# Cross-attention on one core: where VectorE subtracts the last keys' low halves of the tiles that are transposed by DMA

## The chip, the core and the metric

The kernel runs on one core of a Trainium2 chip. The metric is the device time in microseconds (us) of one execution, over several runs. The engines are TensorE (PE: matmuls and transposes; PEld is its weight load), VectorE (DVE), ScalarE (ACT), GpSimd (POOL) and SyncE (SP), which only issues DMAs here. Each engine works through its own queue in order and waits on semaphores for the others.

## What is computed

Cross-attention of 8 batches with 100 queries, 1444 keys, 16 heads and width 128, then a residual and a layer norm, all in fp32:

```python
qh = (q @ W_qs).reshape(B, Lq, N_HEAD, K_DIM)
kh = (k @ W_ks).reshape(B, k.shape[1], N_HEAD, K_DIM)
vh = (v @ W_vs).reshape(B, v.shape[1], N_HEAD, V_DIM)
attn = softmax(einsum('bqhd,bkhd->bhqk', qh, kh) / 8)
out = einsum('bhqk,bkhd->bqhd', attn, vh).reshape(B, Lq, N_HEAD * V_DIM)
x = out @ fc_w + fc_b + residual
return (x - mu) * rsqrt(var + 1e-5) * ln_g + ln_b
```

## The kernel before

The weights are merged first, so that a head needs only its merged queries, the context itself as keys and values, and a merged output matrix. The 16 × 100 = 1600 rows (head and query) of a batch are cut into 13 tiles of 128 rows (the last has 64). A **step** `t` (0 to 12) of batch `b` handles one tile on every engine: each engine has its own loop `body(b, kind)` over the steps, and the order of the lines in it is the order of its queue. `kind` is 0 for batch 0, then 1, 2, 3, then 4 for batches 4 to 6 and 5 (LAST) for batch 7. The tiles form groups 0–2, 3–5, 6–8 and 9–12.

Fp32 products are made of halves: a value is split into a high half (rounded) and a low half (the value less the high half), and three matmuls give one product. In a step TensorE makes the scores of the next tile (L698 to L700, three chunks of up to 512 keys into a ring of five PSUM banks), VectorE their maxima (`mx`, L1077, and `neg_max`, L1081), ScalarE the exponentials (`weights`, L949, L954). The weights of the step's own tile must be transposed, to have keys on the partitions:

- most tiles go through TensorE (L828, L830) into two PSUM banks `tbank`. ScalarE rounds each chunk to `wt_hi` (L1044), VectorE subtracts to `wt_lo` (L1217, function `low_half`), and for the last 36 keys once more (L1221). TensorE reuses a `tbank` when its low half is done.
- the first tile of a group (t = 0, 3, 6, 9; none at t = 0 in batch 0) goes by DMA, in four parts of three slots. GpSimd separates the 16-bit halves of the words (`halve`, L604, into `joined`), SyncE issues transposing DMAs (L499, into `turned`), GpSimd joins them again (`join`, L612, into `joined`). The high halves are then made by VectorE (`high_part`, L1229) two steps later, and by ScalarE (L1035) three steps later for the parts 2 and 3 (in step 12 VectorE makes those too). GpSimd makes the low halves (`low_part`, L620).

The last 36 keys (1444 = 11 × 128 + 36) stand three times below one another in slot 11: the copy on partitions 64 to 99 holds the low half, so that a single matmul (L910, against `ctx_rest`) gives all three products. For a tile that went by DMA this low half is written by **the small subtraction L1264** (36×128, both inputs and the output in SBUF), three steps after the tile's own, so in steps 3, 6, 9 and 12. It waits for `high_done` of part 3. It signals `dma_rest_done`, for which two wait: GpSimd, ahead of the `halve` of part 3 of the next tile by DMA (it overwrites `joined3`), and TensorE, ahead of slot 11 in the product of the group.

The **product** of a group with the context (L906 to L910, into the bank `pv`) runs during the steps of the next group. VectorE multiplies it by the reciprocal sums to `attended` (L1117, L1121) at the first step of the group after that, and TensorE projects it (L917). The reciprocals (L1191, L1193) are made on VectorE in a group's first step, for the group before, and in the very last step after the low halves. They reach all partitions by two DMAs: `recip_line` (L453) and `recip_rows` (L462).

**Side work** fills the steps (`SIDES`): transposing the next batch's context (`ctxT`, L706; high half L978 on ScalarE, low half L1105 on VectorE), in steps 6, 8 and 10, and projecting the later batches' queries (`Q`, L725 to L727; high L970, low L1087, both into `stage`, which SyncE stores to DRAM), in steps of batches 0 to 3 only. TensorE does a step's side work at its end, ScalarE too, and VectorE makes its low half in the following step (`step_before`). Side work takes banks of the ring like the scores: five entries later TensorE needs the bank again, and waits until its reader is done.

Of the kernel before, what the change touches and what calls it, by code (L numbers as in the profile page):

```python
# [72 lines left out]
def cross_attention(nc, x, ctx, w_q, w_k, w_v, fc_w, fc_b, ln_g, ln_b, out):  # L73
# [4 lines left out]
    TILES = -(-ROWS // P)  # L78
# [35 lines left out]
    def by_dma(kind):  # L114
        return [group.start for group in GROUPS if kind or group.start]
# [41 lines left out]
    def step_entries(kind, t):  # L157
# [14 lines left out]
    LATE = {(0, 0): ("q", 1), (0, 1): ("A", 4), (0, 2): ("A", 5), (1, 0): ("q", 2), (1, 1): ("wvT", 0),  # L172
            (1, 2): ("wvT", 1), (2, 0): ("q", 3), (2, 1): ("M", 0), (2, 2): ("X", 0)}
    LATE_STEPS = GROUPS[0].stop
# [39 lines left out]
    with ExitStack() as stack:  # L214
# [859 lines left out]
        def _(dve):  # L1074
# [21 lines left out]
            def q_low(src, n):  # L1096
                part = slice(QB * n, QB * n + QB)
                dve.wait_ge(q_hi_done, n + 1)
                dve.tensor_tensor(q_lo[:, part], src[:, 0:QB], q_hi[:, part].bitcast(F32), ALU.subtract)\
                   .then_inc(q_lo_done, 1)  # L1100
# [40 lines left out]
            def start(e):  # L1141
                src = banks[first_bank[e]]
                if e[0] == "q":
                    q_low(src, e[1])
                elif e[0] == "X":
                    xT_low(src, e[1])
                elif e[0] == "ctxT":
                    ctxT_low(src, 0, e[1])
                elif e[0] == "s":
                    chunk_maximum(src, 0, 0, e[2])  # L1150
                    if e[2] == CHUNKS - 1:
                        tile_maximum(0, 0)
                elif e not in BY_ACT:
                    copy_start(e, src)
# [32 lines left out]
            def reciprocals(b, g):  # L1187

                tiles = slice(GROUPS[g].start, GROUPS[g].stop)
                dve.wait_ge(exp_done, b * NC + CHUNKS * GROUPS[g].stop)  # L1190
                dve.tensor_reduce(total[:, tiles], row_sum[:, tiles, :], AX.X, ALU.add).then_inc(total_ready, 1)  # L1191
                dve.wait_ge(total_ready, b * NG + g + 1)
                dve.reciprocal(recip[:, tiles], total[:, tiles]).then_inc(recip_ready, 1)  # L1193

            def body(b, kind):
                first, last = kind == 0, kind == LAST
                for t in range(TILES):
                    g = group_of(t)
                    r = rows(t)
                    at = P * (t - GROUPS[g].start)  # L1200

                    def next_maximum(c):
                        if last and t == TILES - 1:
                            return
                        tile, bb = (0, b + 1) if t == TILES - 1 else (t + 1, b)
                        chunk_maximum(bank(("s", t + 1, c), kind), bb, tile, c)
                        if c == CHUNKS - 1:
                            tile_maximum(bb, tile)

                    def low_half(c):  # L1210
                        if t in by_dma(kind):
                            return
                        k = turn(kind, t, c)
                        n = len(full_slots(c))
                        part = slice(CS * c, CS * c + n)
                        dve.wait_ge(wt_hi_done, turned(b, kind, k + 1))
                        done = dve.tensor_tensor(wt_lo[g % 2][:, part, at:at + r], tbank[k % TBANKS][:, 0:n, 0:r],  # L1217
                                                 wt_hi[g % 2][:, part, at:at + r].bitcast(F32), ALU.subtract)
                        if n < CS:
                            both = wt_hi[g % 2][LOW, FULL, at:at + r]  # L1220
                            done = dve.tensor_tensor(both, tbank[k % TBANKS][LOW, n, 0:r], both.bitcast(F32),  # L1221
                                                     ALU.subtract)
                        done.then_inc(wt_lo_done, 1)

                    def high_part(tile, p):

                        n, of = dma_tile(b, kind, tile), group_of(tile)
                        dve.wait_ge(joined_done, n * PARTS + (p + 1))
                        dve.tensor_scalar(wt_hi[of % 2][:, PS * p:PS * p + PS, 0:P], joined[p][:, :, :], 1.0, None,  # L1229
                                          ALU.mult).then_inc(dma_hi_done if p < 2 else dma_late_hi_done, 1)  # L1230

                    if t == GROUPS[g].start:
                        if first and g == 2:

                            dve.wait_ge(A_lo_done, 4)
                        if g > 1:
                            attend(b, g - 2)
                        elif not first:
                            attend(b - 1, g + NG - 2)


                    if t - 2 in by_dma(kind):
                        high_part(t - 2, 0)
                        high_part(t - 2, 1)
                    if t == TILES - 1:
                        high_part(GROUPS[g].start, 2)
                        high_part(GROUPS[g].start, 3)

                    next_maximum(0)
                    if t == PROJ_STEP + 2 and not first:  # L1250
                        variance(b - 1, b)
                    low_half(0)
                    next_maximum(1)
                    if first and t < LATE_STEPS:
                        start(LATE[t, 0])
                    next_maximum(2)
                    if t == GROUPS[g].start and (g or not first):
                        reciprocals(*((b, g - 1) if g else (b - 1, NG - 1)))
                    if t - 3 in by_dma(kind):

                        n, there = dma_tile(b, kind, t - 3), group_of(t - 3)
                        dve.wait_ge(*high_done(n, PARTS - 1))
                        both = wt_hi[there % 2][LOW, FULL, 0:P]
                        dve.tensor_tensor(both, joined[PARTS - 1][LOW, PS - 1, :], both.bitcast(F32), ALU.subtract)\  # L1264
                           .then_inc(dma_rest_done, 1)
                    low_half(1)
                    if first and t < LATE_STEPS:
                        start(LATE[t, 1])
                    step_before(b, t - 1, kind) if t else step_before(b - 1, TILES - 1, kind - 1) if kind == 1 else None
                    low_half(2)  # L1270
                    if first and t < LATE_STEPS:
                        start(LATE[t, CHUNKS - 1])
                    if last and t == TILES - 1:
                        reciprocals(b, g)
# [42 lines left out]
```

## Time and profile before

| | us |
|---|---|
| median of 3 runs | 608.29 |
| lowest and highest | 608.04, 608.59 |
| the profiled execution | 608.3 |
| its span, first to last instruction | 606.4 |

| engine | busy us | share |
|---|---|---|
| TensorE matmul | 590.7 | 97% |
| TensorE weight load | 521.4 | 86% |
| VectorE | 480.4 | 79% |
| ScalarE | 406.4 | 67% |
| GpSimd | 410.1 | 68% |

The granted TensorE clock is full in all 40 slices. A row of the waits names who waited, for whom, the time in all, how often, and the longest. A row of the timeline has start, duration, engine, line, operation, output and inputs, count, and in brackets the idle time ahead of it with what ended it. Ends of matmuls are modelled, so one matmul's end lies behind the next one's start.

### The profile page before, as it was taken

The page shows a single profiled execution, that of the slowest core. Times are in us where ns is not written, and L with a number is a line of the kernel's source. Part 1 is how long each engine was busy: PE and PEld are TensorE (multiplying, and loading weights), DVE is VectorE, ACT ScalarE, POOL GpSimd, SP SyncE. Part 2 cuts the span into 40 slices and gives each one's busy share as a digit, 9 for nine tenths or more (in the row PEclk, how much of TensorE's full clock was granted, in tenths as well). Part 3 has the DMA queues.
Part 4 walks back from the last instruction along what each step waited for, and adds up shares of the span by engine and source line. Part 5 has one row for each costly group of instructions (what it writes and reads, how often), then busy time and mean ns, then how long its engine had stood idle before and what let it go on. Part 6 is the DMA issues. An engine that isn't in the chain of part 4 may idle for free.

```text
span 606.4 us, 10894 instructions
## 1 busy us (share of the span) xinstructions
PE 590.7 (97%) x3498; PEld 521.4 (86%) x3498; DVE 480.4 (79%) x1044; ACT 406.4 (67%) x1082; POOL 410.1 (68%) x468
## 2 busy tenths in 40 slices
PE   8999999999999999999999999999999999999997
PEld 8788878898889898898978988789888988889886
DVE  4768987878878789777897688887887688886884
ACT  3767776667767577666767577665776677666771
POOL 5186546976688665876758777596658866597770
PEclk9999999999999999999999999999999999999999
DMA  6124667756546754477544334435323453221241
GB/s 190 38 54 117 141 147 147 189 159 109 133 96 135 162 130 95 98 138 178 124 64 102 107 91 93 81 84 131 94 67 71 95 142 88 60 70 39 66 67 46
DMA packets 152267, 64.19 MB, mean 106 GB/s; under 512 B 135495, under 2 KB 149523, under 8 KB 152211
## 3 DMA queue, kind: packets, MB, share of 16 engines
q1 hardware_dynamic: 151922, 62.51, 46.0%
q10 hardware_dynamic: 288, 0.98, 0.5%
q8 instruction: 29, 0.48, 0.4%
q14 instruction: 28, 0.22, 0.1%
HBM read 27.15 MB, written 11.93 MB: 64 GB/s over the span
## 4 chain that ended last, share of the span: by engine, by line
PE 73%; DVE 20%; ACT 5%; issue 2%; ACTq 0%; DVEq 0%
PE tbank L828 11%; PE ring L698 8%; PE pv L906 8%; PE pv L908 8%; PE pv L907 8%; PE ring L699 8%; PE ring L700 8%; DVE mx L1077 7%; DVE wt_lo L1217 6%; PE ring L917 5%; ACT wt_hi L1044 2%; ACT weights L949 2%; DVE wt_hi L1229 1%; PE ring L706 1%; DVE ctxT_lo L1105 1%
## 5 line engine op out<-in xcount | busy, mean ns | idle before, releaser
L1077 DVE TENSOR_REDUCE mx<-ring 128x1 f32<-128x512 f32 (+1 forms) x309 | 192.5, 653 | 70.0 <-PE ring L700 69.0
L949 ACT ACTIVATE weights<-ring,neg_max 128x512 f32<-128x512 f32 (+1 forms) x309 | 200.8, 661 | 44.7 <-DVE neg_max L1081 43.9
L1044 ACT ACTIVATE wt_hi<-tbank 128x512 fp32r<-128x512 f32 (+1 forms) x219 | 126.3, 577 | 129.5 <-PE tbank L828 86.4
L612 POOL COPY joined<-turned 128x768 uint16<-128x768 uint16 x124 | 126.8, 1062 | 62.6 <-DMA turned<-joined 62.5
L1217 DVE TENSOR_TENSOR wt_lo<-tbank,wt_hi 128x512 fp32r<-128x512 f32 (+3 forms) x219 | 131.6, 613 | 27.0 <-ACT wt_hi L1044 26.6
L620 POOL TENSOR_TENSOR wt_lo<-joined,wt_hi 128x384 fp32r<-128x384 f32 x124 | 114.4, 944 | 45.6 <-DVE wt_hi L1229 31.7
L698 PE MATMUL ring<-ctxT_hi,q_hi 128*128 128x512 f32 (+1 forms) x309 | 133.4, 432 | 1.9 <-DVE stage L1087 1.5
L604 POOL COPY joined<-weights 128x768 uint16<-128x768 uint16 x124 | 100.3, 836 | 50.4 <-ACT weights L949 45.3
L828 PEld LDWEIGHTS tbank<-ident,weights 128*128 128x128 f32 (+1 forms) x803 | 94.6, 140 | 40.6 <-issue 16.9
L828 PE MATMUL tbank<-ident,weights 128*128 128x128 f32 (+1 forms) x803 | 124.8, 271 | 3.6 <-DVE wt_lo L1217 3.1
L906 PE MATMUL pv<-wt_hi,ctx_hi 128*128 128x384 f32 (+1 forms) x341 | 124.0, 364 | 1.0 <-DVE attended L1117 1.0
L699 PE MATMUL ring<-ctxT_lo,q_hi 128*128 128x512 f32 (+1 forms) x309 | 117.9, 382 | 0.0
L908 PE MATMUL pv<-wt_lo,ctx_hi 128*128 128x384 f32 (+1 forms) x341 | 117.6, 345 | 0.0
L907 PE MATMUL pv<-wt_hi,ctx_lo 128*128 128x384 f32 (+1 forms) x341 | 117.5, 345 | 0.0
L700 PE MATMUL ring<-ctxT_hi,q_lo 128*128 128x512 f32 (+1 forms) x309 | 117.3, 380 | 0.0
L906 PEld LDWEIGHTS pv<-wt_hi,ctx_hi 128*128 128x128 f32 x341 | 64.1, 188 | 4.0 <-issue 2.2
L698 PEld LDWEIGHTS ring<-ctxT_hi,q_hi 128*128 128x128 f32 x309 | 58.3, 189 | 9.5 <-DVE stage L1087 2.3
L700 PEld LDWEIGHTS ring<-ctxT_hi,q_lo 128*128 128x128 f32 x309 | 58.0, 188 | 9.4
L907 PEld LDWEIGHTS pv<-wt_hi,ctx_lo 128*128 128x128 f32 x341 | 64.3, 189 | 1.1
L908 PEld LDWEIGHTS pv<-wt_lo,ctx_hi 128*128 128x128 f32 x341 | 64.0, 188 | 1.3
L949 ACT ACTIVATION_READ_ACCUMULATOR weights<-ring,neg_max 128x1 f32 x309 | 62.6, 203 | 0.0
L699 PEld LDWEIGHTS ring<-ctxT_lo,q_hi 128*128 128x128 f32 x309 | 58.7, 190 | 2.7
(133 smaller groups left out, 610.1 us busy)
## 6 DMA issues: line engine op xcount, KB each, us to landing
q_hi<-q_store_hi SPq DMA_DIRECT2D x28, 200.0 KB, 2.5
q_lo<-q_store_lo SPq DMA_DIRECT2D x28, 200.0 KB, 2.7
ctx_in<-in_ctx_dram SPq DMA_DIRECT2D x7, 704.0 KB
recip_rows<-recip_line SPq DMA_DIRECT2D x24, 192.0 KB, 3.7
q_store_hi<-stage SPq DMA_DIRECT2D x16, 200.0 KB, 2.7
q_store_lo<-stage SPq DMA_DIRECT2D x16, 200.0 KB, 3.7
q_store_hi<-stage SPq DMA_DIRECT2D x16, 150.0 KB, 2.6
q_store_lo<-stage SPq DMA_DIRECT2D x16, 150.0 KB, 3.5
```

The source lines that it names most:

```text
L612: pool.tensor_copy(words.rearrange("p (k h) -> p h k", h=2), source[:, :, :].rearrange("p (h s) r -> p h (s r)", h=2)).then_inc(joined_don ...
L698: pe.matmul(o, q_hi[:, lhs], ctxT_hi[:, parity, keys], start=True, stop=False)
L699: pe.matmul(o, q_hi[:, lhs], ctxT_lo[:, parity, keys], start=False, stop=False)
L700: pe.matmul(o, q_lo[:, lhs], ctxT_hi[:, parity, keys], start=False, stop=True).then_inc(scores_ready, 1)
L828: done = pe.transpose(dst[:, i, 0:r], weights[0:r, t % 2, keys_of(s)], ident[0:r, 0:r])
L906: pe.matmul(pv[:, 0:w], ctx_hi[:, s, :], hi, start=(s == 0), stop=False)
L907: pe.matmul(pv[:, 0:w], ctx_lo[:, s, :], hi, start=False, stop=False)
L908: done = pe.matmul(pv[:, 0:w], ctx_hi[:, s, :], lo, start=False, stop=False)
L949: done = act.activation(weights[:, t % 2, START[c]:START[c] + WIDTH[c]], src[:, 0:WIDTH[c]], ACT.Exp, bias=neg_max[:, t:t + 1], accum_out= ...
L1044: act.activation(wt_hi[g % 2][:, CS * c:CS * c + CS, at:at + r], tbank[k % TBANKS][:, :, 0:r], ACT.Copy).then_inc(wt_hi_done, 1)
L1077: dve.tensor_reduce(mx[:, t, c:c + 1], src[:, 0:WIDTH[c]], AX.X, ALU.max).then_inc(chunk_max, 1)
L1217: done = dve.tensor_tensor(wt_lo[g % 2][:, part, at:at + r], tbank[k % TBANKS][:, 0:n, 0:r], wt_hi[g % 2][:, part, at:at + r].bitcast(F32) ...
```

## The change

In VectorE's loop the block with the small subtraction moves from ahead of the second low half to behind the third. It thus stands behind `low_half(1)`, the side work `step_before(...)` and `low_half(2)`. Nothing else is altered. `low_half` does nothing in steps 0, 3, 6 and 9 (but for step 0 of batch 0), whose tile goes by DMA.

```diff
                     if t == GROUPS[g].start and (g or not first):
                         reciprocals(*((b, g - 1) if g else (b - 1, NG - 1)))
+                    low_half(1)
+                    if first and t < LATE_STEPS:
+                        start(LATE[t, 1])
+                    step_before(b, t - 1, kind) if t else step_before(b - 1, TILES - 1, kind - 1) if kind == 1 else None
+                    low_half(2)
                     if t - 3 in by_dma(kind):
 
                         n, there = dma_tile(b, kind, t - 3), group_of(t - 3)
...
                         dve.tensor_tensor(both, joined[PARTS - 1][LOW, PS - 1, :], both.bitcast(F32), ALU.subtract)\
                            .then_inc(dma_rest_done, 1)
-                    low_half(1)
-                    if first and t < LATE_STEPS:
-                        start(LATE[t, 1])
-                    step_before(b, t - 1, kind) if t else step_before(b - 1, TILES - 1, kind - 1) if kind == 1 else None
-                    low_half(2)
                     if first and t < LATE_STEPS:
                         start(LATE[t, CHUNKS - 1])
```

The order of the other engines' instructions stays the same. On VectorE, in step 6 of batch 1 (the `stage` is the low half of step 5's queries; the line of the small subtraction is L1269 after the change):

```order
 L1191 TENSOR_REDUCE total<-row_sum 128x3
 L1193 RECIPROCAL recip<-total 128x3
-L1264 TENSOR_TENSOR wt_hi1<-joined3,wt_hi1 36x128
 L1087 TENSOR_TENSOR stage_57<-ring3,stage_57 128x400
+L1269 TENSOR_TENSOR wt_hi1<-joined3,wt_hi1 36x128
 L1077 TENSOR_REDUCE mx<-ring3 128x1
```

The small subtraction and the side work have changed places.

On VectorE, in step 9 of batch 0, where step 8 left two pieces of side work (the next batch's context and one head's queries):

```order
 L1191 TENSOR_REDUCE total<-row_sum 128x3
 L1193 RECIPROCAL recip<-total 128x3
-L1264 TENSOR_TENSOR wt_hi0<-joined3,wt_hi0 36x128
 L1105 TENSOR_TENSOR ctxT_lo<-ring3,ctxT_hi 128x512
 L1087 TENSOR_TENSOR stage_57<-ring0,stage_57 128x300
+L1269 TENSOR_TENSOR wt_hi0<-joined3,wt_hi0 36x128
 L1077 TENSOR_REDUCE mx<-ring2 128x1
```

It has gone behind both.

On VectorE, from step 12 of batch 1 into step 0 of batch 2 (`attended` is the first instruction of the new batch's step 0; there is no side work here, and batches 2 to 6 read alike):

```order
 L1081 TENSOR_REDUCE neg_max<-mx 128x1
-L1264 TENSOR_TENSOR wt_hi1<-joined3,wt_hi1 36x128
 L1217 TENSOR_TENSOR wt_lo1<-tbank1,wt_hi1 128x4x64
 L1217 TENSOR_TENSOR wt_lo1<-tbank0,wt_hi1 128x3x64
 L1221 TENSOR_TENSOR wt_hi1<-tbank0,wt_hi1 36x64
+L1269 TENSOR_TENSOR wt_hi1<-joined3,wt_hi1 36x128
 L1117 TENSOR_TENSOR attended_49<-pv,recip_rows 128x384
```

It has gone behind the second and third low halves, and stands directly ahead of `attended`.

## Rows read from the trace of the kernel before

**Rows 1.** The page's busy line, and two rows of the waits.

```profile
PE 590.7 (97%) x3498; PEld 521.4 (86%) x3498; DVE 480.4 (79%) x1044; ACT 406.4 (67%) x1082; POOL 410.1 (68%) x468
...
POOL joined L604 <- DVE wt_hi L1264: 4.9, 15, 0.4
...
PE ring L698 <- DVE stage L1087: 1.5, 3, 0.5
```

**Rows 2.** The instructions of L1264: count, least/median/most ns, first and last start.

```profile
L1264 DVE TENSOR_TENSOR wt_hi<-joined,wt_hi x31: 287/326/944, 57.0 to 590.7; 36x128 fp32r<-36x128 f32 x31
```

**Rows 3.** Timeline, batch 1, step 6.

```profile
135.44 0.82 POOL L604 COPY joined<-weights 128x768 uint16<-128x768 uint16 x1
...
135.83 0.58 DVE L1264 TENSOR_TENSOR wt_hi<-joined,wt_hi 36x128 fp32r<-36x128 f32 x1
...
136.44 0.57 DVE L1087 TENSOR_TENSOR stage<-ring,stage 128x400 fp32r<-128x400 f32 x1
...
137.07 0.49 PE L698 MATMUL ring<-ctxT_hi,q_hi 128*128 128x512 f32 x1 [0.51 <-DVE stage L1087]
...
138.56 0.60 ACT L1044 ACTIVATE wt_hi<-tbank 128x512 fp32r<-128x512 f32 x1 [0.26 <-PE tbank L828]
```

**Rows 4.** Timeline, batch 0, step 6.

```profile
56.95 0.80 DVE L1264 TENSOR_TENSOR wt_hi<-joined,wt_hi 36x128 fp32r<-36x128 f32 x1
...
57.59 0.34 PE L908 MATMUL pv<-wt_lo,ctx_hi 128*128 128x384 f32 x1
57.79 0.85 DVE L1087 TENSOR_TENSOR stage<-ring,stage 128x300 fp32r<-128x300 f32 x2
...
58.31 0.66 PE L706 MATMUL ring<-ident,ctx_in 128*128 128x128 f32 x4 [0.39 <-DVE stage L1087]
...
60.62 0.60 ACT L1044 ACTIVATE wt_hi<-tbank 128x512 fp32r<-128x512 f32 x1 [0.70 <-PE tbank L828]
```

**Rows 5.** Timeline, batch 0, step 9.

```profile
74.69 0.94 DVE L1264 TENSOR_TENSOR wt_hi<-joined,wt_hi 36x128 fp32r<-36x128 f32 x1
...
75.13 0.34 PE L907 MATMUL pv<-wt_hi,ctx_lo 128*128 128x384 f32 x1
...
75.31 0.34 PE L908 MATMUL pv<-wt_lo,ctx_hi 128*128 128x384 f32 x1
...
75.67 0.69 DVE L1105 TENSOR_TENSOR ctxT_lo<-ring,ctxT_hi 128x512 fp32r<-128x512 f32 x1
...
76.41 0.41 PE L725 MATMUL ring<-xT_hi,A_hi 128*128 128x300 f32 x1 [0.77 <-DVE ctxT_lo L1105]
...
78.75 0.60 ACT L1044 ACTIVATE wt_hi<-tbank 128x512 fp32r<-128x512 f32 x1 [0.78 <-PE tbank L828]
```

**Rows 6.** Timeline, from batch 4's step 12 into batch 5's steps 0 and 1.

```profile
385.26 3.14 POOL L604 COPY joined<-weights 128x768 uint16<-128x768 uint16 x4 [1.91 <-ACT weights L949]
...
385.70 0.68 DVE L1117 TENSOR_TENSOR attended<-pv,recip_rows 128x384 f32<-128x384 f32 x1
...
391.25 0.60 ACT L1044 ACTIVATE wt_hi<-tbank 128x512 fp32r<-128x512 f32 x1 [0.58 <-PE tbank L828]
```

**Rows 7.** Timeline, ScalarE, batch 7, step 1.

```profile
531.33 0.60 ACT L1044 ACTIVATE wt_hi<-tbank 128x512 fp32r<-128x512 f32 x1 [0.39 <-PE tbank L828]
```

**Rows 8.** Timeline, TensorE, batch 0, step 12.

```profile
95.09 0.41 PE L725 MATMUL ring<-xT_hi,A_hi 128*128 128x300 f32 x1 [0.17 <-DVE stage L1087]
```

**Rows 9.** The tail: timeline, and the landing of the last `recip_rows`.

```profile
596.72 0.32 SPq L462 DMA_DIRECT2D recip_rows<-recip_line  x1
...
599.93 0.84 DVE L1117 TENSOR_TENSOR attended<-ring,recip_rows 128x384 f32<-128x384 f32 x1 [3.23 <-PE ring L910]
...
DMA to landing us min/median/max: 3.0/3.0/3.0
```

**Rows 10.** Timeline, batch 1, step 3.

```profile
115.69 1.76 POOL L620 TENSOR_TENSOR wt_lo<-joined,wt_hi 128x384 fp32r<-128x384 f32 x2
...
116.17 0.67 DVE L1264 TENSOR_TENSOR wt_hi<-joined,wt_hi 36x128 fp32r<-36x128 f32 x1
```

## The prediction

> **What bounds the kernel now.** I read the busy shares first: TensorE is busy 97% of a span of 606.4 us, so a change pays only where it takes one of TensorE's few idle spells away. Next the waits: three of those spells, 1.5 us together, are one pattern, a first score matmul (L698) that waits for VectorE's `stage` (L1087). In the same view GpSimd waits 15 times, 4.9 us in all, for the small subtraction L1264 that this change moves [rows 1]. It runs 31 times, 287 ns at the least, 326 at the median, 944 at the most [rows 2]. Then I read the timeline around the places where VectorE releases TensorE, for what ran just ahead of the releasing instruction, and what ScalarE did next.
>
> **Why the moved instruction is long at some places.** In batch 1, step 6, it starts at 135.83 while GpSimd's copy (135.44, 0.82) runs. It ends at 136.41, 0.15 after that copy's end at 136.26, and takes 0.58 instead of 0.29 [rows 3]. In step 9 of batch 0 it takes 0.94 [rows 5]. So at its old place it is dear: it waits for GpSimd's running instruction, and all of VectorE's queue behind it waits too. The Trainium skill ("SBUF — State Buffer", section "Who interferes with whom") has this as a rule: a VectorE instruction with two SBUF inputs and a GpSimd instruction that reads SBUF exclude each other, and the first to start keeps the port for its whole length. The row agrees (0.58 against 0.29). For this change the rule cuts both ways, since the new place in step 12 has GpSimd copies beside it, and the old one has none.
>
> **Steps 6 and 9 (t = 3, 6, 9): side work gets ahead.** There is no low half in these steps, so the instruction swaps places with the side work alone. The side work's high half always stands ahead of the last keys' high half on ScalarE, so it can't come too late for the new order.
> - Batches 1, 2 and 3, step 6 [rows 3]. `stage` starts at 136.44 and TensorE at 137.07, after 0.51 of idle. In the new order `stage` starts at 135.83, 0.61 sooner, and TensorE's wait is gone. But what is late next is ScalarE: its three exponentials began on a maximum that the change doesn't touch, `ctxT_hi` follows them, and ahead of its next `wt_hi` (138.56) it was idle for only 0.26. TensorE's transposes two chunks later wait for the low half of that `wt_hi`. So of 0.61 about 0.26 is kept, three times: **0.78**. Bounds: 0 if ScalarE gives nothing, 1.83 if all passes.
> - Batch 0, step 6 [rows 4]. `stage` moves from 57.79 to 56.95. TensorE's L706 started 0.52 after `stage` did, which makes 57.47 possible, but its own L908 started at 57.59 and neighbouring matmuls start 0.18 apart [rows 5], so 57.77. It starts at 58.31 now: **0.54** gained. ScalarE was idle 0.70 ahead of its next `wt_hi` (60.62), which is more, so it passes. Lower bound 0.39, the idle printed.
> - Batch 0, step 9 [rows 5]. `ctxT_lo` moves from 75.67 to 74.69. L725 started 0.74 after it, so 75.43 is possible, and 75.49 after TensorE's own last matmul (75.31 + 0.18), against 76.41 now: **0.92** gained, since ScalarE is idle for 0.78 ahead of its next `wt_hi`, and ahead of that for its own side work, which waits for this very L725 and comes sooner with it. Lower bound 0.77.
> - Everywhere else in these steps (all step 3s, step 9 of batches 1 to 6) nobody on TensorE waits for the side work: **0**, and batches 4 to 7 have no side work in steps 3 and 6, so nothing moves there at all.
>
> **What moves the other way there.** GpSimd's copy of the fourth part waits for the small subtraction, then come its transposing DMA and the joins. It is handed over one side instruction later but 0.3 shorter: in [rows 3], 135.83 + 0.57 + 0.03 + 0.29 = 136.72 against 136.41, so 0.3 later, and 0.5 at most in batch 0. GpSimd's joins wait for transposed parts anyway, and the join's consumers on VectorE come two steps later; I take **0**. On SyncE the stores of `stage` stand between the second and third transposing DMA, and they come sooner.
>
> **Step 12 (t = 12): two low halves and side work get ahead.** The instruction now stands last in the step, right ahead of `attended` of the next one. Between its old and new place VectorE was never idle, so `attended` would start at its old time, if the moved instruction again took 0.29. But GpSimd has by then begun four copies in a row: in batch 4 they start at 385.26, and the instruction would start at 385.70 − 0.32 = 385.38 [rows 6]. It waits for the first copy's end (3.14/4 = 0.79, so 386.05), ends 0.15 later at 386.20, and `attended` starts at 386.22 instead of 385.70: **0.52 later, in each of seven batches**. The three maxima behind it and ScalarE's exponentials are late by as much. What covers it: ScalarE was idle 0.58 ahead of its next `wt_hi` (391.25), and TensorE isn't short of anything until then. Cover 0.58 against 0.52: free, barely. At the last such place the cover is 0.39 [rows 7], so **0.13** is lost. If the cover were gone everywhere, 7 × 0.52 = 3.6 would be the price. By the Trainium skill's rule of the port (same page and section) this delay is due; with no such lock it would be nil and the sum 0.13 better. In batch 0 a wait of 0.17 for `stage` in this step [rows 8] also goes; I leave it out of the sum and in the range (it may be 0.3).
>
> **The tail.** In the last batch the moved instruction stands ahead of the last reciprocals, which get 0.32 later (0.29 and the gap behind it). They go through two DMAs. The second is issued at 596.72 and lands 3.0 later, at 599.72; `attended` starts at 599.93, when TensorE is done [rows 9]. With 0.32 more it lands at 600.04, and some 0.05 passes before VectorE starts (as 0.06 do from `stage`'s end at 137.01 to TensorE's start [rows 3]): 600.09, **0.16** lost at the very end. Bounds 0.1 and 0.32.
>
> **Sum.** 0.78 + 0.54 + 0.92 = 2.24 gained, 0.13 + 0.16 = 0.29 lost: 1.95. With half of the 0.3 that is left out in step 12 of batch 0, 2.1. The profiled execution took 608.3 us, 1.9 more than its span of 606.4, and the median of the runs is 608.29, so the same sum holds for both: **606.2 us**, 0.35% less.
>
> **The rivals.**
> - *All of the 0.61 passes in batches 1 to 3, and the tail is free.* For it: TensorE is the engine at 97%. Against it: the 0.26 of ScalarE. It gives 0.54 + 0.92 + 1.83 + 0.3 = 3.6, so 604.7.
> - *Given back.* The waits move to the next release: TensorE runs ahead by 0.5 and meets a bank or a transpose that isn't free. Lower bounds 0.39 + 0.77 gained, 0.13 + 0.32 lost: 0.7, so 607.6. It is within the noise bound below.
> - *Nothing hangs on the order*, as the waits I read belong to another releaser that came nearly as late: 608.2 to 608.5.
> - *Slower, through step 12.* `attended`, and with it the maxima, ScalarE and then TensorE, is late by more than ScalarE's idle of about 0.57. The point from which it decides is that figure. If the instruction can't slip in between two GpSimd instructions that follow without a gap, but has to wait for a second copy, the delay is 0.52 + 0.79 = 1.31, and 0.74 of it is uncovered: 7 × 0.74 = 5.2 lost against 2.1 gained, 611.4. Against it: in step 3 of batch 1 it started at 116.17 within a pair of GpSimd instructions that began at 115.69 and took 1.76, and ended at 116.84, in the middle of what the pair took [rows 10]. So one gets in between two.
>
> **How the numbers follow.** The forecast (605.6 to 607.0) has 0.58, the larger gain (604.5 to 605.6) 0.14, given back (607.0 to 607.8) 0.12, nothing 0.09, slower through step 12 0.07. A measurement of this kernel can tell about 0.2%, 1.2 us, from no change. The first two cases, 0.72, and a little of the third are faster by more than that, within it lie the rest of the third and the fourth, 0.20, and slower is the last, less its mild forms: 0.06. A range from 604.8 to 607.8 leaves out the last two cases and the far end of the second, about 0.18.
>
> **What would show it.** Right: in step 6 of batches 1 to 3 and in steps 6 and 9 of batch 0 TensorE's wait for `stage` or `ctxT_lo` is gone, ScalarE's idle ahead of the next `wt_hi` has shrunk from 0.26 to nil, the moved instruction takes 0.29 in step 6 and some 0.8 in step 12, and `attended` at the batch's start is late by 0.5 against the scores while TensorE's waits don't grow. Wrong: a new wait of TensorE's for `wt_lo` or `attended` in steps 0 and 1, a gain of 0.6 rather than 0.26 per batch, or a last `attended` that starts with the pv matmuls' end as before. What would make the number wrong is above all a GpSimd that reaches its copies at another moment, since step 12's price hangs on 0.12 us (385.38 against 385.26).

## The result, and the profile after

| | before | changed |
|---|---|---|
| median of six runs, us | 608.14 | 605.06 |
| ratio, 95% interval | | 0.9943 [0.9931, 0.9955] |
| span of the profiled execution | 606.4 | 603.0 |

The ratio is taken from fast runs alone: it leaves out one run of the changed kernel, of 1161.8 us, and one of "in all others only" below, of 3284.06, which the printed medians count (without them 604.98 and 608.32). By the ratio, which is not the quotient of the two medians, the changed kernel is 0.57% faster, 3.5 us; by the medians it is 3.1 us.

The forecast was 606.2 (2.1 us, 0.35% less). The direction held, but the gain is 1.0 to 1.4 us larger than its sum. The median lies just inside the range (604.8 to 607.8), and 0.9943 × 608.14 = 604.7 just outside it.

The waits of the whole execution after the change, with those that answer to [rows 1]:

```profile
POOL joined L604 <- DVE wt_hi L1269: 5.2, 12, 0.6
...
PE tbank L828 <- DVE wt_lo L1217: 3.7, 13, 0.3
...
PE ring L725 <- DVE ctxT_lo L1105: 0.6, 1, 0.6
```

The last two of them in the kernel before:

```profile
PE tbank L828 <- DVE wt_lo L1217: 3.1, 10, 0.3
...
PE ring L725 <- DVE ctxT_lo L1105: 1.4, 2, 0.8
```

TensorE no longer waits for a `stage` anywhere: the row of L698 on L1087 of [rows 1] is gone. Of L725's two waits for `ctxT_lo` the one of step 9 is gone. In their place TensorE waits three more times (13 against 10) for a low half. GpSimd waits for the small subtraction about as long as before. Its instructions, to be held against [rows 2]:

```profile
L1269 DVE TENSOR_TENSOR wt_hi<-joined,wt_hi x31: 281/290/646, 57.4 to 590.1; 36x128 fp32r<-36x128 f32 x31
```

**Where the 3.1 us come from.** The two executions have the same instructions, so I took the start of every tile's `neg_max` (104 of them) in both and looked at how the distance grows. Two pairs of them, batch 1, tiles 7 and 8, before the change and then after it:

```profile
135.36 0.16 DVE L1081 TENSOR_REDUCE neg_max<-mx 128x1 f32<-128x3 f32 x1
...
141.02 0.16 DVE L1081 TENSOR_REDUCE neg_max<-mx 128x1 f32<-128x3 f32 x1
```

```profile
133.06 0.15 DVE L1081 TENSOR_REDUCE neg_max<-mx 128x1 f32<-128x3 f32 x1
...
138.33 0.16 DVE L1081 TENSOR_REDUCE neg_max<-mx 128x1 f32<-128x3 f32 x1
```

The distance is 135.36 − 133.06 = 2.30 ahead of the place and 141.02 − 138.33 = 2.69 behind it, so it gave 0.39. Done for all tiles:

| place | distance gained, us | the prediction's term |
|---|---|---|
| batch 0, step 6 | 0.62 | 0.54 |
| batch 0, step 9 | 1.07 | 0.92 |
| batch 0, step 12, into batch 1 | 0.24 | left out, 0.15 of it added |
| batches 1, 2, 3, step 6 | 0.39, 0.41, 0.39 | 0.26 each |
| steps 0 of batches 2, 3, 7 | 0.15 to 0.19, given back one step later | −0.13 at batch 7 |
| every other step of 104 | 0.05 at most | 0 |
| the tail | 0 | −0.16 |

The gains sum to 3.1, the difference of the medians; small steps of 0.05 or less take back 0.1 in all. Another 0.32 lies ahead of the very first maximum, where the code is the same: the start of an execution varies by that and more, and it is why the spans are 3.4 apart.

Batch 1, step 6, after (to be held against [rows 3]):

```profile
133.13 0.82 POOL L604 COPY joined<-weights 128x768 uint16<-128x768 uint16 x1
...
133.41 0.54 DVE L1087 TENSOR_TENSOR stage<-ring,stage 128x400 fp32r<-128x400 f32 x1
...
133.99 0.29 DVE L1269 TENSOR_TENSOR wt_hi<-joined,wt_hi 36x128 fp32r<-36x128 f32 x1
134.01 0.49 PE L698 MATMUL ring<-ctxT_hi,q_hi 128*128 128x512 f32 x1
...
135.38 0.61 ACT L978 ACTIVATE ctxT_hi<-ring 128x512 fp32r<-128x512 f32 x1
...
135.85 0.62 ACT L1044 ACTIVATE wt_hi<-tbank 128x512 fp32r<-128x512 f32 x1
...
137.34 0.41 PE L828 MATMUL tbank<-ident,weights 128*128 128x128 f32 x2 [0.24 <-DVE wt_lo L1217]
```

`stage` runs beside GpSimd's copy without being held (0.54), the small subtraction comes when the copy is over (0.29), and L698 no longer waits. TensorE is 0.76 ahead here (137.07 − 134.01 = 3.06, less 2.30), and gives half back at 137.34, in the wait for `wt_lo`. ScalarE's `wt_hi` follows `ctxT_hi` without idle time.

From batch 4's step 12 into batch 5, after (against [rows 6]):

```profile
380.75 0.16 DVE L1081 TENSOR_REDUCE neg_max<-mx 128x1 f32<-128x3 f32 x1
380.82 0.68 DVE L1217 TENSOR_TENSOR wt_lo<-tbank,wt_hi 128x256 fp32r<-128x256 f32 x2
381.52 0.23 DVE L1221 TENSOR_TENSOR wt_hi<-tbank,wt_hi 36x64 fp32r<-36x64 f32 x1
381.67 0.28 DVE L1269 TENSOR_TENSOR wt_hi<-joined,wt_hi 36x128 fp32r<-36x128 f32 x1
...
381.78 1.61 POOL L604 COPY joined<-weights 128x768 uint16<-128x768 uint16 x2 [1.92 <-ACT weights L949]
...
381.98 0.68 DVE L1117 TENSOR_TENSOR attended<-pv,recip_rows 128x384 f32<-128x384 f32 x1
```

The small subtraction starts 0.11 before GpSimd's first copy, not 0.12 after it. So it isn't held, and `attended` is not late: 0.52 was expected. At the ends of batches 1 to 6 it is the same (0.28 each). Only at the end of batch 0 does it start within a copy, and take 0.33.

### The profile page after: what moved, and what is told of

It is laid out like the page before. It is cut to its first block, busy times and chain, and to the rows that moved or that the text cites. A ratio compares the mean times of both kernels' runs of the same rounds, so it can differ in the third digit from the quotient of the medians.

```text
span 603.0 us, 10894 instructions
## 1 busy us (share of the span) xinstructions
PE 589.5 (98%) x3498; PEld 520.7 (86%) x3498; DVE 475.6 (79%) x1044; ACT 405.4 (67%) x1082; POOL 409.6 (68%) x468
## 4 chain that ended last, share of the span: by engine, by line
PE 71%; DVE 18%; ACT 6%; issue 2%; DMA 2%; POOL 1%; SPq 0%; DVEq 0%; ACTq 0%
PE tbank L828 11%; PE pv L906 8%; PE pv L908 8%; PE pv L907 8%; PE ring L698 8%; PE ring L699 7%; PE ring L700 7%; DVE mx L1077 6%; DVE wt_lo L1217 6%; PE ring L917 5%; ACT weights L949 3%; ACT wt_hi L1044 2%; DMA turned<-joined 2%; DVE wt_hi L1229 1%; PE ring L739 1%
## 5 line engine op out<-in xcount | busy, mean ns | idle before, releaser
L698 PE MATMUL ring<-ctxT_hi,q_hi 128*128 128x512 f32 (+1 forms) x309 | 133.4, 432 | 0.3 <-ACT weights L949 0.3
L698 PEld LDWEIGHTS ring<-ctxT_hi,q_hi 128*128 128x128 f32 x309 | 58.3, 189 | 7.5 <-ACT weights L949 1.6
```

Of the source, the lines that this page charges most:

```text
L698: pe.matmul(o, q_hi[:, lhs], ctxT_hi[:, parity, keys], start=True, stop=False)
```

## The experiments

The theory: the gain arises only at the five places (batch 0, steps 6 and 9; batches 1 to 3, step 6) where TensorE waited for side work behind the small subtraction, and a little in step 12 of batch 0. In batches 1 to 3 ScalarE cuts it. The first rival: it arises wherever the instruction no longer waits for GpSimd (the port). The second: the whole lead passes to TensorE everywhere. The distances below are found as above, against the kernel before unless said otherwise.

| run | median | before, beside it | ratio, 95% interval |
|---|---|---|---|
| new place in batch 0 only | 606.11 | 608.18 | 0.9969 [0.9957, 0.9980] |
| in step 6 of batches 1 to 3 only | 607.15 | 608.18 | 0.9979 [0.9970, 0.9988] |
| in all others only | 608.39 | 608.18 | 1.0000 [0.9991, 1.0009] |
| in step 12 only | 608.08 | 608.40 | 0.9994 [0.9986, 1.0003] |
| old place, one-input copy | 607.82 | 608.18 | 0.9993 [0.9983, 1.0002] |
| old place, maximum as a copy | 605.55 | 607.88 | 0.9967 [0.9954, 0.9980] |
| changed, spare instruction | 604.79 | 608.40 | 0.9947 [0.9933, 0.9960] |
| changed, reciprocals later too | 604.65 | 608.40 | 0.9944 [0.9932, 0.9956] |
| changed, ScalarE's side work later | 602.99 | 608.40 | 0.9914 [0.9900, 0.9927] |
| ScalarE's side work later alone | 606.90 | 607.88 | 0.9982 [0.9973, 0.9990] |
| both, late high halves later | 604.72 | 607.88 | 0.9949 [0.9935, 0.9963] |
| the same, step 12 at the old place | 612.12 | 608.01 | 1.0071 [1.0057, 1.0085] |

### The change in parts

In each of the first four runs the small subtraction stands at its new place where `late` is true, and elsewhere at its old one:

```diff
-                    if t - 3 in by_dma(kind):
+                    late = first
+                    if t - 3 in by_dma(kind) and not late:
+                        small_low()
                     low_half(1)
...
                     low_half(2)
+                    if t - 3 in by_dma(kind) and late:
+                        small_low()
```

*Batch 0 only.*

> Only batch 0 has the small subtraction at its new place (steps 6, 9, 12); batches 1 to 7 keep the old order. Side-work theory (the gain arises only where TensorE waits for VectorE's side work behind the small subtraction): the changed kernel's maxima come earlier by 0.62 us from step 6 on, 1.07 more from step 9, 0.24 more from step 12, and nothing after it: 1.9 us in all, 606.2 against 608.1. Port theory (the gain arises wherever the instruction no longer waits for a GpSimd instruction, and is the 4 us less of VectorE busy time): batch 0 holds 2 of the 18 or so long ones, so about 0.4 us.

Measured: 2.1 us less; the distance grows by 0.61, 1.07 and 0.4 at the three places and by nothing else (later it shrinks by 0.3, in steps of 0.05 or less). As expected of the side-work theory, not of the port's.

*Step 6 of batches 1 to 3 only* (`late = kind in (1, 2, 3) and t == 6`).

> Only step 6 of batches 1, 2 and 3 has the new order. Side-work theory: 0.39 us at each of the three places, 1.2 us in all, 606.9. My prediction's figure was 0.26 each, 0.8 in all. If all that VectorE hands on earlier (0.61 each) passed, 1.8. Port theory: 3 of 18 long ones, 0.6.

Measured: 1.0 us less, and 0.38, 0.41 and 0.40 in the trace. So the prediction's 0.26 was short by a third, and "all passes" is out. The same trace loses 0.51 at the end of batch 0, where nothing was altered. A single step of one trace can thus vary by half a microsecond at that place, and what is read there (0.24 above) is less sure than the five others, which came out alike in every run.

*Everything else* (`late = not first and not (kind in (1, 2, 3) and t == 6)`).

> The complement: batch 0 and step 6 of batches 1 to 3 keep the old order, everything else has the new one (step 3, step 9 and step 12 of batches 1 to 7). Side-work theory: no one on TensorE waits there, 0.0 (607.9 to 608.3), and the maxima of all steps keep their distance to those of before within 0.05 us, but for step 0 of a batch, which is 0.2 early and gives it back in step 1. Port theory: most of the gain, 2 us or more. The slower rival of the prediction (step 12 delays the attended product by 0.52): up to 0.3 to 0.5 slower.

Measured: 1.0000. The distance stays between 0.77 and 0.91 from batch 1 to the end, but for step 0 of batches 2, 3 and 7, which give their 0.16 to 0.20 back. In step 3 of batches 1 to 3 the instruction got short (0.57 to 0.67 before, 0.29 here), and it was worth nothing, since nobody waited there; in most of the steps 9 it is held longer than before (0.47 to 0.51 for 0.29 to 0.39), and that cost nothing. This falsifies the port theory as a statement about all places. But its price of 2 us here was set too high: over all the places that this run moves the holds shrink by only 0.7 us.

*Step 12 only* (`late = t == TILES - 1`).

> Only step 12 of each batch has the new order. From the trace of the changed kernel: batch 0's step 12 gives 0.24 (a wait of TensorE's for the stage is gone), the other batches nothing, and the tail loses 0 to 0.16. So 0.1 to 0.25 gained, 607.9 to 608.0. By the prediction's term the attended product would be 0.52 late in seven batches and 0.3 be lost in all. The small subtraction should take 0.28 to 0.33, since it starts 0.1 ahead of GpSimd's first copy.

Measured: 0.9994, a gain of 0.3 us that its interval doesn't tell from none. In the trace batch 0's step 12 gives 0.34 net, of which 0.25 is lost again near the end of batch 1, where the order is the old one; the other batch ends give nothing. The price that I had put on step 12 doesn't exist in this kernel.

### What the old place cost: the instruction, or its wait for GpSimd

*A copy with one input* in place of the small subtraction, at the old place:

```diff
-                        dve.tensor_tensor(both, joined[PARTS - 1][LOW, PS - 1, :], both.bitcast(F32), ALU.subtract)\
+                        dve.tensor_scalar(both, joined[PARTS - 1][LOW, PS - 1, :], 1.0, None, ALU.mult)\
```

> Old order, but the small subtraction is replaced by a copy of its first input to the same place (one SBUF input; the last keys' low halves of these tiles are thus left as the whole weights). It takes away the wait for GpSimd's running instruction and leaves the place. If that wait is the larger part of what the old place cost, the instruction takes 0.2 to 0.3 at every place, and most of the gain appears without any move: about 0.5 in step 6 and 0.7 in step 9 of batch 0, 0.3 to 0.39 in step 6 of batches 1 to 3, so 2.1 to 2.4 us, 605.8 to 606.0. If the place is what costs, and the wait hardly, it gives under 1 us, 607.3 or more.

Measured: 0.9993. My expectation failed because the run didn't take the wait away. Step 9 of batch 0 in its timeline:

```profile
73.94 0.82 POOL L604 COPY joined<-weights 128x768 uint16<-128x768 uint16 x1
73.96 0.89 DVE L1264 TENSOR_SCALAR wt_hi<-joined 36x128 fp32r<-36x128 f32 x1
```

An fp32 copy with a single SBUF input is held too: 0.89, until 0.09 after GpSimd's end. It became 0.05 to 0.09 shorter at the five places and gave 0.04 to 0.10 at each. So the run decides nothing about the wait, and was repeated in another form.

*A maximum over one element as the copy*:

```diff
-                        dve.tensor_tensor(both, joined[PARTS - 1][LOW, PS - 1, :], both.bitcast(F32), ALU.subtract)\
+                        dve.tensor_reduce(both, joined[PARTS - 1][LOW, PS - 1, :].rearrange("p (r a) -> p r a", a=1), AX.X, ALU.max)\
```

> Old order, and the small subtraction replaced by a maximum over one element, which copies the joined weights (one input; the last keys' low halves of these tiles are thus left as the whole weights). The one-input copy of the run before still took 0.71, 0.89 and 0.52 beside GpSimd's copy, so it didn't take the wait away; the maxima elsewhere in the trace never lengthen. If this one takes 0.25 to 0.3 at all places: step 6 of batch 0 gains 0.45 to 0.55, step 9 0.6 to 0.7, step 6 of batches 1 to 3 0.25 to 0.35 each, so 1.8 to 2.3 us, 605.9 to 606.4. The wait is then two thirds of what the old place cost, and the instruction's own 0.29 the rest. If the place costs, not the wait: less than 1 us.

Measured: 2.3 us less. The instruction, and step 9 of batch 0:

```profile
L1264 DVE TENSOR_REDUCE wt_hi<-joined x31: 282/283/284, 56.1 to 587.9; 36x128 fp32r<-36x128 f32 x31
```

```profile
73.31 1.59 POOL L604 COPY joined<-weights 128x768 uint16<-128x768 uint16 x2
73.33 0.28 DVE L1264 TENSOR_REDUCE wt_hi<-joined 36x128 fp32r<-36x128 f32 x1
```

Same place, same bytes, no hold: all 31 take 282 to 284 ns, even this one, wholly inside a GpSimd copy. The distances are 0.53 and 0.68 in batch 0 and 0.29, 0.31, 0.26 in batches 1 to 3, so 2.07 of the 2.88 us that the move gives at these five places. So taking away the wait for GpSimd alone, with the place kept, is worth about 70% of what the move is worth. It is not 70% of what VectorE loses at the old place: in batches 1 to 3 the instruction took 0.58, half of it the wait, but ScalarE cuts the move's gain there (below). Wait and length count only where TensorE waits for what is queued behind.

This agrees with the Trainium skill ("SBUF — State Buffer", section "Who interferes with whom"): a two-input `tensor_tensor` contends with GpSimd's reads, a `tensor_scalar` may through its 2-port mode, a `tensor_reduce` never does on trn2. The rows here show 0.94, 0.89 and 0.28 for the three at one place.

### What cuts the gain in batches 1 to 3

*A spare instruction ahead of the side work*, in the changed kernel:

```diff
+                    if (first and t in (6, 9)) or (kind in (1, 2, 3) and t == 6):
+                        dve.tensor_reduce(spare[:, :], mx[:, 0, :], AX.X, ALU.max)
```

> The changed kernel with one short spare instruction on VectorE (a 128x3 maximum, 0.15 us, 0.17 with its gap) ahead of the side work, in steps 6 and 9 of batch 0 and in step 6 of batches 1, 2 and 3. ScalarE theory (in batches 1 to 3 TensorE's gain is cut by ScalarE, which leaves about 0.35 of slack on TensorE's side; in batch 0 it isn't cut): 0 lost in batches 1 to 3, where the maxima of tile 8 keep their 0.39, and about 0.17 lost at each place of batch 0 less what TensorE has of slack there (in the changed kernel it doesn't wait there, by 0.1 or so): 0.1 to 0.3 in all. Rival (TensorE's wait is the limit everywhere): 0.17 at each of five places, 0.8 in all.

Measured: 604.79, no slower than the changed kernel (ratio 0.9947 against 0.9943). The distances are 0.64 and 1.05 in batch 0 and 0.38, 0.40, 0.39 in batches 1 to 3. So TensorE isn't waiting for VectorE at any of the five places any more. For batch 0 I had expected 0.1 to 0.3; there too TensorE has more slack than 0.17.

*ScalarE's side work of step 6 behind the first high half of step 7*, in the changed kernel:

```diff
                         if t not in by_dma(kind):
...
                                            tbank[k % TBANKS][:, :, 0:r], ACT.Copy).then_inc(wt_hi_done, 1)
+                        if t == 7 and c == 0:
+                            side(b, 6, kind)
...
-                    side(b, t, kind)
+                    if t != 6:
+                        side(b, t, kind)
```

> The changed kernel, and on ScalarE the side work of step 6 (the high half of the next context, 0.61 us, and in batch 0 of a stage) goes behind the first high half of step 7. ScalarE theory: in batches 1 to 3 the first high half of step 7 is no longer held up, so the rest of VectorE's 0.61 to 0.7 passes: up to 0.3 more at each, and in batches 4 to 6, where ScalarE has the same order, 0.1 to 0.4 more at each. 0.5 to 2 us less than the changed kernel, 603.1 to 604.6. If ScalarE was not the limit: no change, or slower, since VectorE gets the low half of the context later.

Measured: 602.99, another 2.1 us less than the changed kernel and the fastest of all. Batch 1, steps 6 and 7:

```profile
135.80 0.60 ACT L1044 ACTIVATE wt_hi<-tbank 128x512 fp32r<-128x512 f32 x1
...
136.30 0.59 ACT L978 ACTIVATE ctxT_hi<-ring 128x512 fp32r<-128x512 f32 x1
...
137.27 0.52 PE L828 MATMUL tbank<-ident,weights 128*128 128x128 f32 x3
```

The transposes at 137.27 no longer wait for the low half. The distances at these places are 0.74, 0.78 and 0.77 against the kernel before, where the change alone gave 0.39 to 0.41, and batches 4 to 6 give 0.45 each, where the change gives nothing. So ScalarE was the limit.

*The same edit on the kernel before.*

> The kernel before (old place of the small subtraction), with ScalarE's side work of step 6 behind the first high half of step 7. Theory of two limits in a row: in batches 1 to 3 VectorE's late stage is the limit before, so nothing is gained there, or 0.1 at most; in batches 4 to 6 there is no such stage, ScalarE is the limit, and 0.45 each is gained: 1.3 to 1.4 us in all, 606.8 to 607.0. If both changes added up independently, batches 1 to 3 would give 0.37 each here too: 2.5 us, 605.8.

Measured: 606.90, 1.0 us less. Batches 4, 5 and 6 give 0.45, 0.45 and 0.43, and batches 1, 2 and 3 nothing (under 0.08). In those, VectorE's late `stage` is the first limit and ScalarE's order the second: freeing the second alone is worth 0, the first alone 0.4, both 0.76.

*The reciprocals behind the side work too*, in the changed kernel (the two lines move down to the small subtraction).

> The changed kernel with the two reciprocal instructions (0.35 us with gaps) also behind the side work. In the changed kernel TensorE no longer waits for the side work in batch 0 and is held by ScalarE in batches 1 to 3, so by the side-work theory nothing is left to gain there: 605.0, within 0.3 of the changed kernel. If VectorE's release were still the limit, up to 0.35 at each of five places, 1.7.

Measured: ratio 0.9944 against 0.9943, nothing, as expected. The distances at the five places are those of the change (0.61, 1.06, 0.38, 0.40, 0.39). VectorE's order isn't what the five places wait for any more.

### The hold in step 12: it exists, and the changed kernel misses it by 0.11 us

*The late high halves of step 12 behind the first low half*, on the fastest kernel:

```diff
-                    if t == TILES - 1:
-                        high_part(GROUPS[g].start, 2)
-                        high_part(GROUPS[g].start, 3)
                     next_maximum(0)
...
                     low_half(0)
+                    if t == TILES - 1:
+                        high_part(GROUPS[g].start, 2)
+                        high_part(GROUPS[g].start, 3)
```

> The changed kernel with ScalarE's side work of step 6 behind the first high half of step 7 (603.0 so far), and in step 12 VectorE's two late high halves (1.01 us) behind the first low half and not ahead of the first maximum. In step 12 TensorE waits 0.32 to 0.34 for that low half in batches 1 to 5. Expected: these waits go, 0.3 to 0.5 at each of five to seven places, 1.5 to 3 us, 600 to 601.5. Against it: GpSimd's last low halves and its copies for the next batch start a microsecond later; if the transposing DMAs were short of slack, nothing is gained.

Measured: 604.72, slower than the fastest kernel. Nearly all of TensorE's waits for that low half are gone (0.2 us in all for 2.2), but against the fastest kernel only two of seven batch ends gain (0.46 and 0.51), three give nothing, and the ends of batches 0 and 1 lose 1.0 and 3.5. Why three give nothing wasn't settled. The reason of the loss stands in its timeline at batch 1's end:

```profile
165.18 1.29 POOL L631 TENSOR_TENSOR x_in<-x_in,rows_in 100x512 f32<-100x512 f32 x1
...
165.95 2.97 DVE L1271 TENSOR_TENSOR wt_hi<-joined,wt_hi 36x128 fp32r<-36x128 f32 x1
...
166.42 2.35 POOL L604 COPY joined<-weights 128x768 uint16<-128x768 uint16 x3
...
169.08 0.83 POOL L604 COPY joined<-weights 128x768 uint16<-128x768 uint16 x1 [0.30 <-DVE wt_hi L1271]
...
169.76 0.45 PE L906 MATMUL pv<-wt_hi,ctx_hi 128*128 128x448 f32 x1 [2.22 <-DVE attended L1120]
```

The small subtraction begins in the middle of a GpSimd instruction and takes 2.97 us: until 0.15 after the end of a run of four instructions. It got in only when GpSimd itself stopped, at the copy of the fourth part, which waits for it. TensorE then waits 2.22. At batch 0's end the small subtraction takes 2.22 too, until the end of three copies.

*The small subtraction of step 12 back at its old place*, with the rest of that kernel kept:

> The kernel of the run before (ScalarE's side work of step 6 later, the late high halves of step 12 later), with the small subtraction of step 12 back at its old place, ahead of the second low half. There the small subtraction had stretched to 2.97 and 2.22 us at two batch ends, since it began within a run of GpSimd instructions, and 1.2 and 3.4 us were lost at the two batch starts behind it. If that stretch is the whole loss, these losses go (at the old place it starts 1 us sooner, ahead of GpSimd's four copies, and waits for one instruction at most, 0.3 to 0.8) and the gain of 0.2 to 0.3 per batch start remains: 600 to 602. If the late high halves themselves cost it (GpSimd's low parts and copies coming later), it stays at 604 to 605.

Measured: 612.12, the slowest of all. My expectation (one instruction's wait at most) is refuted:

```profile
91.71 1.28 POOL L631 TENSOR_TENSOR x_in<-x_in,rows_in 100x512 f32<-100x512 f32 x1
91.75 3.69 DVE L1266 TENSOR_TENSOR wt_hi<-joined,wt_hi 36x128 fp32r<-36x128 f32 x1
92.94 2.36 POOL L604 COPY joined<-weights 128x768 uint16<-128x768 uint16 x3
```

It begins 0.04 after GpSimd and is held for the whole run, 3.69 us; at the end of batch 1 it is 3.70. The distance to the fastest kernel falls by 5.4 and 4.2 us in the steps behind these two, which is all of the loss and more; at two of the other batch ends this kernel gains 0.5, at three nothing.

The loss is larger than the hold, because TensorE's clock falls after it. TensorE's first matmul behind the wait, and the granted clock (PEclk) in two stretches of 3.4 us:

```profile
96.33 0.48 PE L725 MATMUL ring<-xT_hi,A_hi 128*128 128x300 f32 x1 [3.71 <-DVE stage L1090]
```

```profile
core 0: us, PE busy (x) PEld busy (x) DVE busy (x) ACT busy (x) POOL busy (x), PEclk, DMA share, GB/s
96.50:99.90 3.40, 3.40 (x11) 3.02 (x12) 1.85 (x5) 0.79 (x2) 0.00 (x0) 0.50 0.76 187
99.90:103.30 3.40, 3.40 (x18) 3.06 (x17) 2.50 (x8) 1.54 (x6) 0.00 (x0) 1.00 1.10 228
```

TensorE idles for 3.71 us and starts again at 96.33. From 96.5 on the granted clock is 0.50 (1.2 GHz) for 3.4 us, while TensorE is busy throughout, then full again (2.4 GHz). By an estimate from these rows, 3.4 us at half clock do 1.7 us less of work: 3.71 + 1.7 = 5.4, the fall of the distance. The same happens behind batch 1's end, here (from 175.0) and in the run before (from 171.3, after the wait of 2.22). In the kernel before and in the changed one the clock is full in all 40 slices, so this plays no part in the change itself.

## Why the prediction was right or wrong, point by point

- **What bounds the kernel, and where it gives.** Right: the places are those that I named, and all others but batch 0's step 12 give nothing (the complement at 1.0000).
- **Why the old place is dear.** Right, now measured: the wait for GpSimd alone is worth 2.07 us at the five places, of the 2.88 that the move gives there.
- **Batches 1 to 3, "of 0.61 about 0.26 is kept".** The mechanism held (freeing ScalarE gives the rest), the size did not: 0.39 to 0.41, so 1.19 for 0.78. This is the term of the sum that was mis-sized most. The term was taken from ScalarE's printed idle time. But back-to-back instructions of ScalarE overlap: after the change `ctxT_hi` runs from 135.38 to 135.99 and the next starts at 135.85, 0.14 earlier than the end. The cover was the 0.26 of idle and those 0.14. VectorE's lead was underrated as well, 136.44 − 2.30 − 133.41 = 0.73 for 0.61, but ScalarE cuts it.
- **Batch 0, steps 6 and 9.** 0.62 and 1.07 for 0.54 and 0.92. My terms counted the start of TensorE's first matmul, and that came where I had put it. But what follows a wait is longer too: the four transposes that waited took 0.66 before [rows 4] and L725 took 0.41 [rows 5]; without the wait they take 0.60 and 0.30:

```profile
57.44 0.60 PE L706 MATMUL ring<-ident,ctx_in 128*128 128x128 f32 x4
```

```profile
74.54 0.30 PE L725 MATMUL ring<-xT_hi,A_hi 128*128 128x300 f32 x1
```

In these two rows a wait costs its idle time and about 0.1 behind it. This is argued from them, not tested by itself.
- **Step 12, "0.52 later, in each of seven batches", and the 0.13 at batch 7.** This is the step that failed. The instruction isn't late there, but ahead of GpSimd, since the row of VectorE got shorter by more than I allowed: from `neg_max` to `attended` 385.70 − 384.23 = 1.47 before and 381.98 − 380.75 = 1.23 after. VectorE's row before:

```profile
384.23 0.16 DVE L1081 TENSOR_REDUCE neg_max<-mx 128x1 f32<-128x3 f32 x1
384.41 0.29 DVE L1264 TENSOR_TENSOR wt_hi<-joined,wt_hi 36x128 fp32r<-36x128 f32 x1
384.73 0.69 DVE L1217 TENSOR_TENSOR wt_lo<-tbank,wt_hi 128x256 fp32r<-128x256 f32 x2
385.44 0.23 DVE L1221 TENSOR_TENSOR wt_hi<-tbank,wt_hi 36x64 fp32r<-36x64 f32 x1
```

The 0.24 lie in the joints. Before, the small subtraction started some 0.03 after `neg_max`'s end, the low half 0.03 after the small subtraction's, and `attended` 0.03 after L1221's. After, the low half starts about 0.08 before `neg_max`'s end, the small subtraction 0.08 before L1221's, and `attended` 0.03 after the small subtraction's. I had kept the old joints. So its start was not 0.12 behind GpSimd's copy but 0.11 ahead. With a margin of a tenth of a microsecond, that it went well is luck. The fine margin was named in the prediction's last lines, but no chance had been given to its working in the kernel's favour.
- **Batch 0, step 12**, left out of the sum "and in the range": 0.24, and 0.3 to 0.5 in the other runs with the new order there. TensorE's wait for `stage` is gone, so it is right in kind; the size isn't sure. Two runs give 0.25 and 0.53 of it back within the next batch, and the run on step 6 alone lost 0.51 at this place without any change to it.
- **The tail, −0.16.** It didn't come: the last `attended` starts 0.48 after the start of the last pv matmul, as before, which I had named as a sign of being wrong. `recip_line` is issued at 590.82, which is 0.2 later than before if both are counted from the last pv matmul, but its data landed sooner, so that `recip_rows` could be issued at 592.97, 2.15 after it, where before 2.77 passed. A single landing varies by more than the term (those of `recip_line` take 1.6 to 6.8 us in the kernel before).
- **The sum.** 1.19 + 0.62 + 1.07 + 0.24 = 3.12, where I had 2.24 + 0.15 − 0.29 = 2.1. Of the difference of 1.0, 0.41 is batches 1 to 3, 0.29 the losses that didn't come, 0.23 what follows the waits in batch 0, and 0.09 batch 0's step 12.
- **The rivals.** "All passes" is refuted by the run on step 6 alone and by ScalarE's. "Given back" and "nothing hangs on the order" are out. "Slower, through step 12" has a mechanism that exists, but not in this kernel: two other kernels show holds of 2.2 to 3.7 us. Its price was put together otherwise than it came (0.74 uncovered at each of seven batch ends, where it was 5.4 and 4.2 at two), so that its 611.4 is near the 612.1 of the last run is chance. My evidence against it, that one instruction got in between two of GpSimd's in [rows 10], doesn't hold in general.

## What to carry to other kernels

A short VectorE instruction with both inputs in SBUF belongs behind whatever TensorE waits for, and where GpSimd is idle by its own waiting. If it must run beside GpSimd, give it a form that isn't held. Before pricing a move, ask at each place who waits for what is queued behind it, and take the cover not as the printed idle time but from start to start, since instructions overlap. A margin of a tenth of a microsecond between two engines is not one to price by: 0.23 of earlier start decided whether step 12 cost anything. And where TensorE is held up for microseconds, look at its clock behind the wait too.

When a released engine gives back half of its lead, look for the next one in the same step: where two limits stand in a row, freeing the second alone is worth nothing, the first alone only the lead up to the second, and both together the whole.

## What the runs showed of the hardware that I had not expected

- A held instruction of VectorE is not held for one GpSimd instruction, but in two of these kernels for a whole run of them: 2.22, 2.97, 3.69 and 3.70 us, until GpSimd itself had to wait. In other places it got in at the first boundary ([rows 10], and 0.33 in step 12 of batch 0 of the changed kernel, within four copies). What decides between the two wasn't settled. The Trainium skill's page "SBUF — State Buffer" (section "SBUF: two separate sides") says that the first to start keeps the port for its whole instruction; the runs agree for one instruction, and show that the loser need not get the port at its end.
- An fp32 copy with one SBUF input (`tensor_scalar`, 36×128) is held like the two-input subtraction (0.89 against 0.94), while a `tensor_reduce` that copies the same data is not (0.28).
